# A selective-scan layer on eight cores: a reordered prologue, moved norm rows and weight units, output and x tiles in halves

## The diff under test

- Prologue: the kept C rows (`Cev0`) of the second half are made by one group of matmuls (`kept_C`) behind the convolution, and taken inside step 0; the first x projection moves behind `small_BC(2)`; half of the projection of step 1 moves ahead of `do_X(0)`. On VectorE two B builds move ahead of the small work on D and A. On GpSimd the C builds of step 0 move behind the load of the second x weights and into step 0.
- SyncE keeps the first weights in HBM ahead of the C rows.
- The four norm rows (`lnrow`, steps 10 to 13) are loaded ahead of `times_C(4 * s + 2)` and not at the end of the step.
- In the last two steps of a window SyncE loads the weight units in the odd one (six, at n = 0, 2, ... 10), not two in the even and four in the odd one.
- Output tiles are finished and stored, and x tiles (`xres`) loaded, in two halves of 512 columns.

```diff
             if i < NOT:
-                eng.wait_ge(qX2[0], 16 * (i + 1))
+                eng.wait_ge(qX2[0], 32 * (i + 1))
             else:
...
             sync.dma_start(out=h_Wx[0].rearrange("p (k c) -> p k c", c=128), in_=wx[:]).then_inc(qWxs, 16)
-            sync.wait_ge(aSP, NPR)
+            sync.wait_ge(qWz, 16)
+            sync.dma_start(out=h_Wz[0].rearrange("p (k c) -> p k c", c=128), in_=wz[:]).then_inc(qWzs, 16)
+            sync.wait_ge(qWx, 32)
+            sync.dma_start(out=h_Wx[1].rearrange("p (k c) -> p k c", c=128), in_=wx[:]).then_inc(qWxs, 16)
+            sync.wait_ge(aLC, 1)
             sync.dma_start(out=h_C[0], in_=Cev0).then_inc(qCS, 16)
...
-                    if q is not None and q % 2 == 0 and n in (13, 15):
+                    if q is not None and q % 2 == 0 and q % NJ != NJ - 2 and n in (13, 15):
                         wo_load(6 + 3 * q + (n - 13) // 2)
-                    if q is not None and q % 2 == 1 and n in (2, 5, 8, 11):
+                    if q is not None and q % 2 == 1 and q % NJ != NJ - 1 and n in (2, 5, 8, 11):
                         wo_load(6 + 3 * (q - 1) + 2 + (n - 2) // 3)
+                    if q is not None and q % NJ == NJ - 1 and n in (0, 2, 4, 6, 8, 10):
+                        wo_load(6 + 3 * (q - 1) + n // 2)
                     if s == NJ - 1 and n in (5, 7, 9, 11, 13, 15):
...
                         yg_store(s)
-                    if s == 0 and n == 0:
-                        wz_keep(0)
-                    if s == 0 and n == 1:
-                        wx_keep(1)
                     if 1 <= s <= NK and n == 8:
...
                     for k in range(NK):
-                        tensor.matmul(pYt[:, 768 + 32 * t:796 + 32 * t], xnT[:, k, tok(2 * P + t)], Wpre[:, k, 128:156],
-                                      start=(k == 0), stop=(k == NK - 1))
+                        ins = tensor.matmul(pYt[:, 768 + 32 * t:796 + 32 * t], xnT[:, k, tok(2 * P + t)], Wpre[:, k, 128:156],
+                                            start=(k == 0), stop=(k == NK - 1))
+                if P < 2:
+                    for k in range(NK):
+                        ins = tensor.matmul(pYt[0:4, 512:768], Wpre[:, k, 156:160], xnT[:, k, two(P)], start=(k == 0), stop=(k == NK - 1))
+                ins.then_inc(pLP, 1)
+            def kept_C():
+                tensor.wait_ge(aDT, 1)
                 for k in range(NK):
-                    ins = tensor.matmul(pYt[0:4, 512:768], Wpre[:, k, 156:160], xnT[:, k, two(P)], start=(k == 0), stop=(k == NK - 1))
-                ins.then_inc(pLP, 1)
+                    ins = tensor.matmul(pXt[1][0:4, 0:512], Wpre[:, k, 156:160], xnT[:, k, 512:1024], start=(k == 0), stop=(k == NK - 1))
+                ins.then_inc(pLC, 1)
...
                 if s == 0 and tc % 3 == 0:
-                    tensor.wait_ge(gCD, (6, 8, 12, 16)[tc // 3])
+                    tensor.wait_ge(gCD, NPR * (tc // 3 + 1))
                 if s % NJ == 0 and w >= 1:
...
-            for P in range(NPR):
+            for P in range(3):
                 turn_x(2 * P)
                 turn_x(2 * P + 1)
-                if P == 3:
-                    tensor.wait_ge(qWx, 16)
-                    project("x", 0, 0, range(NK))
                 if P >= 1:
                     small_BC(P - 1)
-                small_dt(P)
+                if P < 2:
+                    small_dt(P)
+            turn_x(6)
+            turn_x(7)
+            small_dt(2)
+            small_BC(2)
+            tensor.wait_ge(qWx, 16)
+            project("x", 0, 0, range(NK))
+            tensor.wait_ge(aXT, 2 * NPR)
             project("x", 0, 1, range(NK))
+            small_dt(3)
+            small_BC(3)
             tensor.wait_ge(qWD, 16)
...
             conv0(0)
-            small_BC(NPR - 1)
             conv0(1)
+            kept_C()
             tensor.wait_ge(aSP, NPR)
...
                 ins.then_inc(pDQ, 1)
+            tensor.wait_ge(qWx, 32)
+            tensor.wait_ge(aU, 1)
+            project("x", 1, 0, range(0, 4))
             do_X(0)
-            tensor.wait_ge(aDT, 1)
+            project("x", 1, 0, range(4, 8))
+            tensor.wait_ge(aLC, 1)
             do_X(1)
-            tensor.wait_ge(qWx, 32)
-            for h in range(2):
-                tensor.wait_ge(aU, h + 1)
-                project("x", 1, h, range(NK))
+            tensor.wait_ge(aU, 2)
+            project("x", 1, 1, range(NK))
...
                 for n in range(NS):
-                    if 2 <= 16 * s + n + 1 < NG:
+                    if s == 0 and n < 2:
+                        do_X(n + 2)
+                    elif 4 <= 16 * s + n + 1 < NG:
                         do_X(16 * s + n + 1)
...
                 scalar.wait_ge(pLP, 2 * P + 2)
-                scalar.copy(out=Cev0[:, two(P)], in_=pYt[0:4, 512:768])
+                if P < 2:
+                    scalar.copy(out=Cev0[:, two(P)], in_=pYt[0:4, 512:768])
                 scalar.copy(out=Ct[0][:, pair, :], in_=both[:, :, 0:12])
...
             take_BC(1)
+            take_xnT(3)
             take_dt(2)
+            take_BC(2)
             scalar.wait_ge(qC, 16 * 5)
             scalar.activation(out=A_neg[:], in_=A_neg[:], func=AF.Exp).then_inc(aC, 1)
-            take_xnT(3)
             take_x(0, 0)
-            take_BC(2)
-            take_dt(3)
             scalar.activation(out=st2[:, 6:7], in_=cns[:, 0:1], func=AF.Softplus)
             take_x(0, 1)
+            take_dt(3)
+            take_BC(3)
             scalar.wait_ge(pDT, 1)
...
             scalar.activation(out=st2[:, 7:8], in_=cns[:, 0:1], func=AF.Silu)
-            take_BC(3)
             take_u(0)
...
                                           scale=A_neg[:, j * NS + n:j * NS + n + 1]).then_inc(aE, 1)
+                    if s == 0 and n == 0:
+                        scalar.wait_ge(pLC, 1)
+                        scalar.copy(out=Cev0[:, 512:1024], in_=pXt[1][0:4, 0:512]).then_inc(aLC, 1)
+                    if s == 0 and n == 1:
+                        take_x(1, 0)
                     if s == 0 and n == 3:
-                        take_x(1, 0)
                         take_x(1, 1)
...
-            scalar.wait_ge(qOG, 16 * NOT)
+            scalar.wait_ge(qOG, 32 * NOT)
             scalar.wait_ge(gYG, NSTEP)
...
             norm_two(3)
+            build_BD0(0)
+            build_BD0(1)
             vector.wait_ge(qC, 16 * 5)
...
             vector.tensor_scalar(out=A_neg[:], in0=A_neg[:], scalar1=-1.0, scalar2=None, op0=ALU.mult).then_inc(vC, 1)
-            build_BD0(0)
-            build_BD0(1)
             build_BD0(2)
...
+            def x2_load(i, h):
+                hs = slice(h * 512, (h + 1) * 512)
+                gpsimd.dma_start(out=xres[:, hs], in_=x[tok(i), hs]).then_inc(qX2[0], 16)
...
             wz_load(0)
-            gpsimd.wait_ge(vC, 2)
-            ddiag_of(0)
-            build_CD0(0, 0)
-            build_CD0(0, 3)
-            build_CD0(1, 0)
-            build_CD0(1, 3)
             gpsimd.wait_ge(gK, 1)
...
             wx_load(1)
+            gpsimd.wait_ge(vC, 2)
+            ddiag_of(0)
             gpsimd.wait_ge(DTU, 2)
-            build_CD0(2, 0)
-            build_CD0(3, 0)
-            build_CD0(2, 3)
-            build_CD0(3, 3)
...
                 turn = j == NJ - 1 and 0 <= s and w + 1 < NW
-                if s == 0:
-                    wx_load(2)
                 if more:
...
                     gpsimd.tensor_copy(out=xs[:, 0:3], in_=hist[:, pj, 0:3]).then_inc(gK, 1)
+                if s == 0:
+                    for P in range(NPR):
+                        build_CD0(P, 0)
+                    wx_load(2)
                 if s >= 1:
...
                     if qp % 2 == 0 and i >= 1:
-                        gpsimd.wait_ge(qOG, 16 * i)
+                        gpsimd.wait_ge(qOG, 32 * i)
                     gpsimd.wait_ge(aOA, qp + 1)
...
                     gpsimd.tensor_copy(out=hist[:, pj, 0:3], in_=xs[:, T:T + 3]).then_inc(gHU, 1)
+                if s == 0:
+                    for P in range(NPR):
+                        build_CD0(P, 3)
                 if s < NSTEP and first_phase(s)[0] == "x":
...
                     ddiag_of(pj)
-                if s == 0:
-                    for P in range(NPR):
-                        build_CD0(P, 6)
                 wo_quarter(s, 0)
...
                     for P in range(NPR):
-                        build_CD0(P, 9)
+                        build_CD0(P, 6)
                 if qp is not None:
...
                     build(w, 9, 10)
+                if s == 0:
+                    build_CD0(0, 9)
+                    build_CD0(1, 9)
                 if more:
...
                     gpsimd.tensor_tensor(out=dtu[:], in0=dt[p % 2][:], in1=ut[p % 2][:], op=ALU.mult).then_inc(DTU, 1)
+                if 10 <= s <= 13:
+                    r, dst = s - 10, (lng, lnb, scb, rr)[s - 10]
```

(40 more changed lines are left out.)

## The computation

```python
xn = _layernorm(x, axis=-1)
# x_s, z, B_s, C_s, dt = split(xn @ W_in.T)          d_inner 2048, 16 states, dt rank 64
# x_s = silu(conv4(x_s) + conv_b);  dt = softplus(dt @ W_dt.T + b_dt);  A = -exp(A_log)
dA = jnp.exp(dt_t[..., None] * A)
h = dA * h + dt_t[..., None] * b_t[:, None, :] * u_t[..., None]
y = jnp.einsum('bdn,bn->bd', h, c_t)
# attn = layernorm(xn + ((ys + u * D) * silu(z)) @ W_out.T) * ln_g + ln_b
# ffn  = (xn @ CB.T) * (SCB / 127) + bias
x = x + attn + ffn
```

## Baseline

| what | before |
|---|---|
| time, median of 3 | 2582.8 us |
| the profiled execution, time / span | 2590.19 / 2588.7 us |
| VectorE (DVE) busy | 2426.6 us, 94% |
| TensorE (PE) busy | 2157.4 us, 83% |
| ScalarE (ACT) busy | 2031.1 us, 78% |
| GpSimd (POOL) busy | 1651.4 us, 64% |
| spans of the 8 cores | 2544.0 to 2588.7 us |
| mean granted TensorE clock of the cores | 0.949 to 0.966 |

### Profiler output for the unedited kernel

How to read it: one execution, slowest core, us unless ns; L and a number is a source line. 1 busy time by engine, 2 the same in 40 slices (tenths; PEclk the granted TensorE clock), 3 DMA queues, 4 the chain that set the end, 5 groups by cost and what they waited for, 6 DMA issues and landing times.

```text
span 2588.7 us, 61453 instructions; the slowest of 8 cores (2544.0 to 2588.7 us)
## 1 busy us (share of the span) xinstructions
PE 2157.4 (83%) x20104; PEld 1411.2 (55%) x20104; DVE 2426.6 (94%) x1349; ACT 2031.1 (78%) x2396; POOL 1651.4 (64%) x1471
## 2 busy tenths in 40 slices
PE   5788778777788988898688988898788898888888
PEld 3555555555555655565455655565555555555553
DVE  6999999999999999999899999999899999999967
ACT  5788888777688888989588888888878788888822
POOL 4655565455766666666786666766696666665663
PEclk9989998999899999999899999999999999999989
DMA  5899999987999999999999999999989999988884
GB/s 132 133 166 178 186 186 162 155 151 167 197 188 193 202 196 192 198 185 196 182 203 191 183 194 196 209 198 203 201 163 172 187 185 192 189 179 170 174 215 136
DMA packets 1106317, 471.32 MB, mean 182 GB/s; under 512 B 1031380, under 2 KB 1037780, under 8 KB 1106008
## 3 DMA queue, kind: packets, MB, share of 16 engines
q1 hardware_dynamic: 1082536, 412.07, 84.9%
q0 software_dynamic: 22752, 55.13, 10.3%
q10 hardware_dynamic: 720, 0.19, 0.0%
HBM read 207.48 MB, written 57.18 MB: 102 GB/s over the span
## 4 chain that ended last, share of the span: by engine, by line
PE 28%; DVE 20%; issue 19%; DMA 13%; ACT 8%; POOL 8%; SPq 2%; DVEq 1%; ACTq 0%; POOLq 0%
DVE hb L1217 19%; PE pM_t L641 9%; DMA hT_d<-hb 4%; PE pM_t L765 4%; PE pY_t L624 4%; PE pX_b L602 3%; DMA hT_a<-hb 3%; ACT dA_c L1016 2%; PE pX_a L602 2%; POOL hb L1339 2%; DMA hT_b<-hb 2%; PE pM_t L673 2%; DMA hT_c<-hb 1%; ACT dA_d L1016 1%; SPq L372 1%
## 5 line engine op out<-in xcount | busy, mean ns | idle before, releaser
L1339 POOL TENSOR_TENSOR hb<-hb,Cbc 128x1024 bf16<-128x1024 bf16 x256 | 543.9, 2124 | 154.1 <-DVE hb L1217 125.0
L1217 DVE TENSOR_TENSOR_SCAN hb<-dA_c,carry,pX_a 128x1024 bf16<-128x1024 f32 x192 | 447.6, 2331 | 47.1 <-PE pX_a L602 20.0
L1217 DVE TENSOR_TENSOR_SCAN hb<-dA_b,carry,pX_b 128x1024 bf16<-128x1024 f32 x192 | 447.8, 2332 | 8.2 <-PE pX_b L602 4.2
L1217 DVE TENSOR_TENSOR_SCAN hb<-dA_d,carry,pX_b 128x1024 bf16<-128x1024 f32 x192 | 445.7, 2321 | 8.5 <-PE pX_b L602 7.6
L1217 DVE TENSOR_TENSOR_SCAN hb<-dA_a,carry,pX_a 128x1024 bf16<-128x1024 f32 x192 | 445.6, 2321 | 5.0 <-PE pX_a L602 4.5
L641 PE MATMUL pM_t<-xnT,wx 128*128 128x512 bf16 x1024 | 291.1, 423 | 24.3 <-DMA xnT<-h_xnT 16.8
L641 PE MATMUL pM_t<-xnT,wz 128*128 128x512 bf16 x1024 | 262.7, 391 | 0.2 <-ACT dt_b L1057 0.2
L602 PE MATMUL pX_b<-BD,dtuT_b 128*128 128x128 bf16 x2048 | 167.3, 228 | 84.5 <-DVE hb L1217 82.3
L602 PE MATMUL pX_b<-BD,dtuT_a 128*128 128x128 bf16 x2048 | 163.8, 225 | 84.6 <-DVE hb L1217 82.7
L602 PE MATMUL pX_a<-BD,dtuT_a 128*128 128x128 bf16 x2048 | 159.7, 222 | 67.5 <-DVE hb L1217 61.2
L602 PE MATMUL pX_a<-BD,dtuT_b 128*128 128x128 bf16 x2048 | 161.9, 224 | 62.4 <-DVE hb L1217 58.7
(11 more groups left out here) (340 smaller groups left out, 5474.7 us busy)
## 6 DMA issues: line engine op xcount, KB each, us to landing
wo_a<-h_WoU SPq DMA_DIRECT2D x25, 512.0 KB, 4.6
wo_b<-h_WoU SPq DMA_DIRECT2D x25, 512.0 KB, 4.8
wo_c<-h_WoU SPq DMA_DIRECT2D x25, 512.0 KB, 4.5
wo_d<-h_WoU SPq DMA_DIRECT2D x25, 512.0 KB, 4.4
wo_e<-h_WoU SPq DMA_DIRECT2D x25, 512.0 KB, 5.4
wo_f<-h_WoU SPq DMA_DIRECT2D x25, 512.0 KB, 4.7
ff<-x POOLq DMA_DIRECT2D x24, 512.0 KB, 5.7
wx<-h_Wx SPq DMA_DIRECT2D x48, 256.0 KB
```

Source lines behind the costliest of these rows:

```text
L1217: vector.tensor_tensor_scan(out=hb[:, hb_of(g), :], data0=dA[g % NE][:], data1=pXt[g % 2][:], initial=first, op0=ALU.mult, op1=ALU.add).th ...
L1339: gpsimd.tensor_tensor(out=h, in0=h, in1=Cbc[:, k, :], op=ALU.mult).then_inc(gH, 1)
```

## Measured

Slower: a run takes 1.7% more time than it did.

The changed kernel took 2624.17 us (median of 5 runs, 2620.04 to 2681.74) where the kernel before took 2592.42 us beside it: 1.0167 times the time of before, 95% interval 1.0126 to 1.0207. The ratio leaves out disturbed runs, the medians and ranges do not. The change made the kernel slower, by about 43 us.

What follows compares the result with a forecast made beforehand. VectorE, busy 94% of the span, was taken to bound the kernel, so only idle time could be won. Prologue 10, norm rows and weight units 5, halves 0 summed to 15 us: 2568 us, range 2556 to 2582.

Steps and rivals of the forecast that it cites:

- The output and x tiles in halves: Halved output and x tiles run on GpSimd, 64% busy; claimed worth nothing to 1 us.
- The way to the slow side: Denser DMA issues delay just-in-time transposes, 2 us for each of 24 output tiles, ending near 2616 us; slower by over 1%: 0.04.
- The prologue: Before and around the first scans: reordered loads, projections and builds cut VectorE's idle time, together about 10 us.
- the gap ahead of the third scan: In the prologue, VectorE's 4.83 us standstill behind the second scan was to shrink to about 1 us.
- the 4.1 us near 80 us: Two VectorE gaps near 80 us (2.63 and 1.45), where TensorE waits for C units, were to fall to nearly nothing.
- The dtu halves: In the prologue, each took 1.65 us while GpSimd was building; the change lets builds wait until dtu is made.
- Norm rows and weight units: In the steps, rows moved to mid-step and the turn's weight units spread save perhaps 5 us of VectorE's hT_d transfer waits.

## Review

### Why the prediction was wrong

The forecast was 2568 us and a small gain; the kernel became 1.67% slower. One term was wrong and decided it.

**The output and x tiles in halves were put at nothing to 1 us, because GpSimd was busy for only 64% of the span. That is the step that failed, and the main cause of the slowdown.** With tiles whole again and all else of the change kept, the kernel took 0.9946 of the time before; with the halves alone in the kernel before, 1.0213, which is 55 us on 2592. Of the 24 tiles 23 are finished while scans still follow, so that is 2.4 us for each of them. The average of 64% hid that GpSimd's program is tight in one place: from its first operation on the normalisation of an output tile to the last product with `Cbc` of the even step (the kept product) it waited for nothing but its own results in the step read closely (step 34), and in none of the 23 such stretches of the kernel before longer than 0.99 us. TensorE needs that product ahead of the fifth scan's input in the next step, and VectorE stands when it is late: 5.2 us before and 71.8 us after, ahead of the fifth and sixth scans of these 23 steps. The halves lengthen the stretch from 9.42 to 12.18 us, by 1.57 us of arithmetic in smaller pieces and 1.19 us of issuing one more store and load. A part of the price comes on top of the wait itself: after standing for the product TensorE ran at a granted clock of 0.50 in 15 of the 23 steps (2 before), its work up to the sixth scan's input took 6.13 us instead of 3.42 us in the step read closely, and 20.0 of the 71.8 us stand there. Two kernels isolate it. Three multiplies that nobody reads, 2.5 us a tile, put into that stretch of the kernel before cost 1.81%; put some 17 us earlier in the same steps, where GpSimd was idle for 4.48 us, they cost 0.04%, within the interval of no change.

**The way to the slow side** was named as denser transfers that delay the transposes, ending near 2616 us. The size was near by luck, the mechanism was another. VectorE's waits for all four transposed tiles were 23.0 us before, 20.6 us with the change and 29.2 us with the halves alone in the kernel before (medians of the eight cores), so this mechanism gives at most some 6 of the 55 us. With the arithmetic on the tile whole but all transfers still in halves the kernel took 1.0048 of the time before, against 1.0167 with the arithmetic in halves too and 0.9946 with whole tiles. The remainder of some 26 us is the price of the issues on GpSimd as far as its size tells (23 times 1.06 us); that no part of it is a disturbance among transfers was not shown separately.

**The prologue** was put at about 10 us. On the slowest cores of the two traces step 1 begins 9.5 us earlier, and 12.0 us in the medians of the eight cores. The parts were off and made up for each other: the first scan starts 5.6 us earlier, not 3, the gap ahead of the third scan is gone, not merely cut to 1 us, of the 4.1 us near 80 us some 1.5 stay, and a new gap of 3.47 us stands at the seventh scan on the slowest core. There VectorE waits for the transposing transfer of the third scan's result, which took 7.0 us from its issue; on one other core it waits 5.21 us, on the other six 0.56. The dtu halves took 0.43 us each against 1.65 with GpSimd building at the same time.

**Norm rows and weight units** were put at 5 us. Between 430 and 590 us, where the norm rows are fetched, the waits for transposed tiles fell from 9.1 to 1.5 us on the slowest cores and from 5.6 to 1.1 us in the mean of the eight. The longest wait of the kernel before, 6.7 us in step 31, is not there after. But the forecast called the turn's weight units spread, and the edit gathers them: six loads in the odd step instead of two in the even one and four in the odd. The whole change without the halves saves 14 us (7 to 21) by the timed runs, where the forecast had 15 for it; how these divide between prologue, rows and units was read from single traces and not tested by runs.

What a reader of the trace before could have seen: TensorE's wait for the kept products stood in the list of its waits, 37.5 us in 30 waits, and 8.8 us of it in nine of the 23 places where the halves go; so the product was already late in places there, and no microsecond could be added ahead of it for nothing.

### What to carry to other kernels

The busy share of an engine says nothing about the place where work is added: look up the next thing that the engine hands to another, and how much idle time stands between the two in the timeline. Where that is none, count every added instruction in full, for every tile, and if the work has to be there, move other work out of the stretch; a pad of known length in one place and then in another tells in two runs whether a stretch is tight. Cutting an operation in halves to start a transfer sooner can pay only if somebody waits for that transfer; here its price was paid by the engine that issues. And when a wait names an engine whose work had long been done, look for the transfer behind it, and look at more than one core before a single wait is given a meaning.

### What the runs showed of the hardware

Halving GpSimd's operations is dear for the one with a single tensor input and cheap for the others: 1194 ns for 1024 columns against twice 771 ns for 512, but 2367 against twice 1276. By a straight line through each pair, an estimate, some 350 ns of every first and some 185 ns of every second do not shrink with the columns. The Trainium skill, page "GPSIMD Engine Reference", section "3.1 Elementwise — side-by-side cycle accounting", lists the dispatch and the join of its 8 cores as costs of each instruction beside those of the elements, and the trace agrees with such a part, by these numbers.

A store or load that GpSimd issues keeps it 0.53 to 0.62 us, for 256 KB as for 512 KB (mean of the stores 605 against 615 ns, of the loads 540 against 532 ns), and a store first waits 0.58 us for the last operation to report. In the stretches shown the operations that follow one another with a wait between them stood about 0.15 us apart.

A late input can cost TensorE more than the wait. In step 35 after the change it stood idle for 3.41 us, its granted clock fell from 1.00 to 0.50 meanwhile, and the eight convolution matmuls behind it took 3.76 us, against 2.11 us before at a granted clock of 1.00. In the odd steps from 19 to 63 the clock was at the lower level there in 12 to 15 of 23 steps on every core with the change, and in 1 to 3 before.
